# Expert blocks: turning and splitting the next block's rows ahead of a block's own products

**Profiler page.** The page is one execution under the profiler, slowest core; times in us unless marked ns, Lnnn a source line. Parts: engine busy times, 40 slices in busy tenths (PEclk is TensorE's granted clock), DMA queues, the critical chain, the costliest instruction groups (busy, mean ns, idle before and its releaser), DMA issues.

```text
span 572.6 us, 12291 instructions
## 1 busy us (share of the span) xinstructions
PE 533.1 (93%) x4030; PEld 397.6 (69%) x4031; DVE 422.9 (74%) x831; ACT 305.4 (53%) x470; POOL 226.5 (40%) x280
## 2 busy tenths in 40 slices
PE   7899999999999999998989999999999998988992
PEld 4788888889888888886856666666555554653371
DVE  2978988797889888898878567345456663889892
ACT  4866664655656556654553344443443323688581
POOL 2000130503315562155667867735455541840023
PEclk9999999999999999998999999999999999999978
DMA  7995336345462664526131382326366544500003
GB/s 255 314 337 193 118 100 224 138 149 178 152 223 74 186 203 133 180 75 213 39 102 32 90 252 50 85 59 203 85 117 140 119 76 147 174 2 1 1 19 128
DMA packets 72271, 76.82 MB, mean 134 GB/s; under 512 B 29400, under 2 KB 62556, under 8 KB 72220
## 3 DMA queue, kind: packets, MB, share of 16 engines
q1 hardware_dynamic: 67452, 65.83, 37.5%
q0 software_dynamic: 4768, 10.30, 6.0%
HBM read 60.94 MB, written 11.76 MB: 127 GB/s over the span
## 4 chain that ended last, share of the span: by engine, by line
PE 48%; DVE 17%; issue 11%; POOL 9%; DMA 7%; ACT 6%; SPq 1%; POOLq 0%; ACTq 0%; DVEq 0%
PE psum_half L1434 5%; PE psum_half L1435 4%; PE psum_half L1436 4%; DVE ffn_area L821 3%; PE psum_half L919 3%; PE psum_half L921 3%; PE psum_half L920 3%; POOL placed_rows L499 3%; PE psum_half L1460 3%; PE psum_half L1462 2%; PE psum_half L1461 2%; DVE moe_area L821 2%; DVE hid L803 2%; DMA ffn_area<-xn_rows,book 2%; DVE hid_hl L811 2%
## 5 line engine op out<-in xcount | busy, mean ns | idle before, releaser
L919 PE MATMUL psum_half<-xt_area,ffn_area 128*128 128x256 f16 x512 | 139.6, 273 | 1.9 <-DVE ffn_area L788 1.4
L921 PE MATMUL psum_half<-xt_area,ffn_area 128*128 128x256 f16 x512 | 139.6, 273 | 0.0
L920 PE MATMUL psum_half<-xt_area,ffn_area 128*128 128x256 f16 x512 | 139.5, 273 | 0.0
L602 ACT ACTIVATE gelu_g<-psum_half 128x512 f32<-128x512 f32 x64 | 37.9, 593 | 72.0 <-PE psum_half L921 71.9
L942 PE MATMUL psum_half<-ffn_area,hid_hl 128*128 128x256 f16 x256 | 70.3, 275 | 5.7 <-ACT E_out L565 5.7
L945 PE MATMUL psum_half<-ffn_area,hid_hl 128*128 128x256 f16 x256 | 70.4, 275 | 0.0
L944 PE MATMUL psum_half<-ffn_area,hid_hl 128*128 128x256 f16 x256 | 70.4, 275 | 0.0
L821 DVE SCALAR_TENSOR_TENSOR ffn_area<-stage,ffn_area 128x1024 f16<-128x1024 f32 x46 | 60.9, 1338 | 3.1 <-ACT ffn_area L615 2.3
L1434 PE MATMUL psum_half<-moe_area,ffn_area 128*128 x156 | 59.2, 380 | 2.8 <-issue 1.7
L1305 DVE SCALAR_TENSOR_TENSOR hid<-psum_half,book,gelu_g 128x512 f32<-128x512 f32 x39 | 29.2, 749 | 43.3 <-PE psum_half L1436 41.2
L803 DVE SCALAR_TENSOR_TENSOR hid<-psum_half,gelu_g 128x512 f32<-128x512 f32 x64 | 44.1, 689 | 20.7 <-ACT gelu_g L602 18.7
(11 more groups left out here) (265 smaller groups left out, 1156.4 us busy)
## 6 DMA issues: line engine op xcount, KB each, us to landing
stage<-in_Wi SPq DMA_DIRECT2D x16, 1024.0 KB, 5.2
stage<-in_guT SPq DMA_DIRECT2D x8, 1024.0 KB, 6.0
stage<-in_Wo SPq DMA_DIRECT2D x7, 1024.0 KB, 6.2
ffn_area<-moe_rows SPq DMA_DIRECT2D x16, 256.0 KB, 4.5
xt_area<-in_dnT SPq DMA_DIRECT2D x6, 512.0 KB, 7.1
xb_sb<-in_x SPq DMA_DIRECT2D x8, 256.0 KB, 2.9
residual_rows<-xb_sb SPq DMA_DIRECT2D x8, 256.0 KB, 7.2
xn_rows<-XN SPq DMA_DIRECT2D x8, 256.0 KB
```

Of the source, the lines that this page charges most:

```text
L919: nc.tensor.matmul(o, wh[:, k, f], XTh[:, k, tok], start=(k == 0), stop=False)
L920: nc.tensor.matmul(o, wh[:, k, f], XTl[:, k, tok], start=False, stop=False)
L921: last = nc.tensor.matmul(o, wl[:, k, f], XTh[:, k, tok], start=False, stop=(k == KD - 1))
```

**Timings so far.**

| What | Value |
|---|---|
| time, median of 3 runs | 576.48 us (576.09 to 577.41) |
| profiled execution, its own time | 574.41 us |
| its span in the trace | 572.6 us |
| TensorE (PE) busy | 533.1 us, 93% of the span |
| VectorE (DVE) busy | 422.9 us, 74% |
| ScalarE (ACT) busy | 305.4 us, 53% |
| GpSimd (POOL) busy | 226.5 us, 40% |
| chain that ended last, PE's share | 48% |

**Computes.**

```python
logits = jnp.clip(xf @ router_w.T, -CLAMP, CLAMP)
...
topk_p, topk_i = jax.lax.top_k(probs, TOP_K)
dense_gate = jnp.zeros((N, N_EXPERTS), probs.dtype).at[jnp.arange(N)[:, None], topk_i].add(topk_p)
out = jnp.zeros_like(xf)
for eid in range(N_EXPERTS):
    xe = xf * dense_gate[:, eid:eid + 1]
    gu = xe @ gate_up_w[eid].T
    gate, up = jnp.split(gu, 2, axis=-1)
    hidden = jax.nn.silu(gate) * up
    out = out + hidden @ down_w[eid].T
return x + out.reshape(B, S, D)
```

**Modification.** The turned and split rows `xgT` get three buffers in place of one; the two new ones lie behind the split hidden rows, in space that is used later. On TensorE a block now begins with the transposes of the next block's rows and goes on with its own gate and up products; before, those transposes stood behind the products. On ScalarE and VectorE the split of the next block's rows moves to the head of the block likewise. The PSUM bank of the transposes stays single, and GpSimd's program is not touched.

```diff
-        xgT = mix[:, 2 * UNR * D:2 * UNR * D + KD * P].bitcast(F16).rearrange("p (h k s) -> p h k s", h=2, k=KD)
...
+        later = base + 2 * UNR * KE * P
+        xgT = [at.bitcast(F16).rearrange("p (h k s) -> p h k s", h=2, k=KD) for at in
+               [mix[:, 2 * UNR * D:2 * UNR * D + KD * P]] + [adapt[:, later + n * KD * P:later + (n + 1) * KD * P]
+                                                             for n in range(UNR - 1)]]
...
         def moe_act(act):
...
             def block(j, u, last=False):
+                if not last:
+                    split_x(j + 1, (u + 1) % UNR)
                 act.wait_ge(gu_done, 2 * j + 1)
                 nc.scalar.activation(sg, pG[0][:, :], ACT.Silu,
                                      scale=tab[:, bass.ds(j * 4, 1)]).then_inc(silu_done, 1)
-                if not last:
-                    split_x(j + 1)
...
         def moe_dve(dve):
...
             def block(i, u, first=False, last=False, between=None):
                 j = i * UNR + u
+                if not last:
+                    split_x(j + 1, (u + 1) % UNR)
...
                 nc.vector.scalar_tensor_tensor(hm, up_bank(j, u), tab[:, bass.ds(j * 4 + 1, 1)], sg,
                                                ALU.mult, ALU.mult).then_inc(hm_done, 1)
-                if not last:
-                    split_x(j + 1)
...
         def moe_pe(pe):
...
             def block(i, u, first=False, last=False, between=()):
                 j = i * UNR + u
+                if not last:
+                    transpose_x(i + 1 if u == UNR - 1 else i, (u + 1) % UNR)
                 gate_up(i, u)
...
-                if not last:
-                    if not late:
-                        next_expert()
-                    transpose_x(i + 1 if u == UNR - 1 else i, (u + 1) % UNR)
+                if not last and not late:
+                    next_expert()
                 back = out_of(j)
                 if not first and back:
                     down(i if u >= back else i - 1, (u - back) % UNR)
```

More of the change, by code:

```diff
@@ L1185, in moe_act, with split_x @@
         def moe_act(act):
-            def split_x(j):
+            def split_x(j, u):
                 act.wait_ge(xt_done, j + 1)
-                nc.scalar.activation(xgT[:, 0], pX[:, 0:D].rearrange("p (k s) -> p k s", k=KD), ACT.Copy,
+                nc.scalar.activation(xgT[u][:, 0], pX[:, 0:D].rearrange("p (k s) -> p k s", k=KD), ACT.Copy,
                                      scale=SN).then_inc(xh_done, 1)
@@ L1219, in moe_act @@
             cond_act(act)
-            split_x(0)
+            split_x(0, 0)
             act.wait_ge(y_done, NB - 1)
@@ L1285, in moe_dve, with split_x @@
         def moe_dve(dve):
-            def split_x(j):
+            def split_x(j, u):
                 dve.wait_ge(xh_done, j + 1)
-                nc.vector.scalar_tensor_tensor(xgT[:, 1], pX[:, 0:D].rearrange("p (k s) -> p k s", k=KD), SN,
-                                               xgT[:, 0], ALU.mult, ALU.subtract).then_inc(xl_done, 1)
+                nc.vector.scalar_tensor_tensor(xgT[u][:, 1], pX[:, 0:D].rearrange("p (k s) -> p k s", k=KD), SN,
+                                               xgT[u][:, 0], ALU.mult, ALU.subtract).then_inc(xl_done, 1)
             def emit(i, u):
@@ L1322, in moe_dve @@
             held = dve.alloc_register("held_dve")
-            tl, rl = cond_dve(dve, held, lambda: split_x(0))
+            tl, rl = cond_dve(dve, held, lambda: split_x(0, 0))
             g = NB - 1
@@ L1433, in gate_up @@
                         wl = GUl[:, k, bass.ds(e, 1), h * FE:(h + 1) * FE].rearrange("p e f -> p (e f)")
-                        nc.tensor.matmul(bank[:, :], xgT[:, 0, k, :], wh, start=(k == 0), stop=False)
-                        nc.tensor.matmul(bank[:, :], xgT[:, 1, k, :], wh, start=False, stop=False)
-                        last = nc.tensor.matmul(bank[:, :], xgT[:, 0, k, :], wl, start=False, stop=(k == KD - 1))
+                        nc.tensor.matmul(bank[:, :], xgT[u][:, 0, k, :], wh, start=(k == 0), stop=False)
+                        nc.tensor.matmul(bank[:, :], xgT[u][:, 1, k, :], wh, start=False, stop=False)
+                        last = nc.tensor.matmul(bank[:, :], xgT[u][:, 0, k, :], wl, start=False, stop=(k == KD - 1))
                     last.then_inc(gu_done, 1)
```

**After the run.** The edit cost 2.1% of the run time.

The kernel became slower: 588.00 us, median of 3 runs (586.26 to 590.10), against 576.48 us (576.09 to 577.41). The ratio is 1.0206 (95% interval 1.0166 to 1.0245). The profiled execution took 588.0 us, with a span of 586.2 us (before: 574.41 us, 2 us under its median, and 572.6 us).

What follows compares the result with a forecast made beforehand. TensorE was taken to set the pace in the expert stage. Stalls of 13 us, less some 4 us already lost before and 1.1 us won, gave about +8 us: 584.0 us, range 579.5 to 588.5.

Steps and rivals of the forecast that it cites:

- The chain from a block's end to landed rows: Late expert blocks: 6.7 us pass from the end of block x-3, through scatter x-5 and gather x, to landed rows.
- A stall in every second block: Rows 29 to 38: TensorE stands still 2.6 us in every second block, as a late block gives the next gather time.
- The sum: Expert stage: 13 us of stalls, less some 4 us already lost before, less 1.1 us won, about +8 us.
- the term of the stalls: Blocks 29 to 38: five pairs lose 5 x 2.6 = 13 us against back-to-back blocks of 4.13 us.
- That a stall costs only its own length: Late expert blocks: each stall was counted at 2.6 us of TensorE standing still, with nothing added for the products behind it.
- Earlier gathers lose at most a microsecond: Expert blocks ahead of the late ones: gathers have a full block more in hand, so at most 1 us is lost.
- The change can win about 1.1 us: Block 26: the one visible wait for a split, 1.15 us, goes; elsewhere in blocks 24 to 36 this work is already hidden.

**Why the prediction was right in direction and mechanism, and short in size.**

The main cause: in the late expert blocks (28 on), the change asks for a block's gathered rows before that block's predecessor has run its products, but GpSimd issues that gather only behind a scatter which waits for output rows; there, where the down products run two blocks late, the scatter ahead of gather x waits for what TensorE finishes at the end of block x-3. TensorE therefore stood idle for 11.9 us between 420 and 475 us of the span. With nothing altered but GpSimd's order (each gather ahead of that scatter) the changed kernel fell from 588.0 to 574.8 us. With the new order kept only in blocks 0 to 26 it took 577.5 us, level with the 576.4 us of the kernel before.

- **The chain from a block's end to landed rows: right.** The prediction put 6.7 us from the end of a block to the landing of the rows that hang on it. In the changed kernel the five long waits show 6.2, 7.6, 6.3, 6.5 and 6.6 us from the head of one transpose pair, where the earlier block had just ended, to the next one that had waited. The 7.6 us is the gather that took 4.23 us to land, where others took 2.8 to 3.8 us. The page "DMA: Bandwidth & Descriptors" of the Trainium skill, section "Anatomy of one DMA — SWDGE (gpsimd) path", says that a DMA's semaphore wait is done on the issuing sequencer before dispatch; the trace agrees: GpSimd sat idle for 2.97 us ahead of one scatter, and the gather behind it was issued 2.03 us after that scatter, never before it.
- **A stall in every second block: right.** The waits were 1.79, 3.17, 2.03, 2.23 and 2.15 us in alternate blocks, with 0.35 and 0.19 us in two of the blocks between, 11.9 us in all; 13 us (five times 2.6) was forecast.
- **The sum: short in the term of the stalls.** The forecast was 13 us of stalls from rows 29 to 38, less 4 us that the kernel before lost there already, less 1.1 us won, so about +8 and 584.0 us; measured +11.5 us, 588.0, close to the upper end of the range (588.5). The two profiled executions lie 13.6 us apart (588.0 and 574.41), of which 13.3 us show at the first product behind the expert blocks (489.01 and 475.74 us). The forecast counts against back-to-back blocks of 4.13 us (418.82 to 422.95 in the kernel before), ten of which take 41.3 us. From the transposes of row 28 to those of row 38 the changed kernel took 474.84 - 415.94 = 58.9 us, so it lost 17.6 us; the kernel before took 464.03 - 418.82 = 45.2 us, so it lost 3.9 us. With the wait of 1.15 us in block 26 that went, and 0.8 us lost in early blocks, this makes 17.6 - 3.9 - 1.15 + 0.8 = 13.35 us, close to the 13.3 us. So the term that was too small is the stalls: 17.6 us where 13 were forecast. Of these, 11.9 us are the waits, 2.3 us are pieces of a few tenths around them, and 3.4 us are the lower clock behind two of them. The range was wide enough to hold what the sum had left out.
- **That a stall costs only its own length: wrong.** The prediction put the cost behind a stall at nothing. After the waits of 3.17 and 2.03 us the granted clock fell (0.83 between 430 and 440 us, 0.88 between 440 and 450 us, before 1.00), and the two blocks behind them took 439.88 - 434.14 = 5.74 us and 452.12 - 446.19 = 5.93 us without a wait, against 4.13 us: 3.4 us more. Behind the waits of 1.79, 2.23 and 2.15 us the products kept the full clock; what decides between the two cases stays open. The page "TensorE: Matmul & The Clock Gate" of the Trainium skill, section "HAM oscillation — how this bites in real kernels", says that TensorE, kept waiting by DMA between bursts of products, starts the next burst at the lower clock. The trace agrees behind the wait of 3.17 us, where three products took 1.28 us in place of 0.64 us from the first on. Behind the wait of 2.03 us it agrees in part, as five products ran at the full clock before the fall, and behind the other three long waits it does not: there the measurement decides.
- **"Earlier gathers lose at most a microsecond": right in size, not in cause.** By 360 us the changed kernel was 0.8 us late (the transposes of block 14's hidden rows start at 358.68 us, before at 357.87 us). Between 288 and 420 us no wait for a gather shows; the granted clock between 288 and 300 us was 0.86 where it had been 1.00, after a wait of 1.70 us (1.34 before) for the hidden rows of block 0. The changed kernel with each gather one place earlier, and the kernel with the new order in blocks 0 to 26 only, show the same 0.86; the kernel before with each gather one place earlier shows 1.00.
- **"The change can win about 1.1 us": the wait went, a gain in the end is hardly there.** The idle 1.15 us in block 26 is gone in the changed kernel. With each gather one place earlier the changed kernel is a quarter of a per cent faster than the kernel before (ratio 0.9975, 0.9954 to 0.9996), and the profiled spans are 572.5 and 572.6 us. In steady blocks the transposes and splits had been hidden already: the eleven blocks from row 13 to row 24 took 401.89 - 351.79 = 50.10 us before and 400.11 - 350.00 = 50.11 us in the changed kernel.

**What to carry to other kernels.**

Work that is pulled ahead asks for its inputs earlier. Follow the input back to the instruction that issues its load, and through the program order of the engine that issues it: here a gather stood behind a scatter that waits for the end of the pipeline, so the distance was fixed in blocks, and the two buffers that the change added did not lengthen it (11.9 us of waits). Move the issue together with the use, and count a stall of TensorE at more than its length where the granted clock falls behind it.

**What the runs showed of the hardware that had not been expected.**

The lower clock behind a stall: after 3.17 us of waiting the products ran at half speed (1.28 us for three, else 0.64 us), after 2.03 us of waiting they did so only from the sixth product on, and after 1.79, 2.23 and 2.15 us not at all. The two slow blocks cost 1.6 and 1.8 us on top of the waits. Gathers of the same size took from 2.76 to 4.23 us to land, counted from their issue, within 60 us of one execution. And taking away the waits for gathers from the kernel before won nothing that could be measured (577.79 us beside 576.42 us): in the profiled execution its expert blocks ended 0.8 us earlier, and a wait of 1.1 us in the stage behind them (0.2 us before) took that back.
